# Reordered loads, products and first stage, a third buffer for x, and a shorter verdict in a signed graph-attention kernel

### What does this kernel compute?

```python
def reference(x, adj, W, a):            # x 4096x128, adj 4096x4096, fp32
    m, v = mean(x, 1), var(x, 1)
    h = maximum((x - m) / sqrt(v + 1e-5), 0)
    hw = h @ W
    pos, neg = (adj > 0), (adj < 0)
    h_plus, h_minus = pos @ hw, neg @ hw
    e_plus = leaky_relu(h_plus @ a1 + h_minus @ a2, 0.2)
    e_minus = leaky_relu(h_minus @ a1 + h_plus @ a2, 0.2)
    scores = where(adj > 0, e_plus[None, :], -9e15)
    scores = where(adj < 0, e_minus[None, :], scores)
    return x + (softmax(scores, axis=1) * adj) @ hw
```

### Which lines change?

- On TensorE and ScalarE the first stage's steps come in another order, and GpSimd normalizes a fourth group (7) in ScalarE's place. Four of the eight projections to hw come ahead of the last spreading of u.
- `LOADS` and `PRODUCTS` are new orders. Kind "d" is a score load of two tiles by two columns of blocks, and replaces b02 and b03 in row 0. Products begin 00 10 20 21 01 11 and no longer 10 00 01 21 20 11; the last six are 25 35 46 36 57 24 and no longer 47 25 35 36 46 27.
- Row 0's "s" pieces are scored all first halves before all second halves. `VECTOR_ORDER` and `G_BEFORE_CHUNK` follow.
- A kind "m" (`SCORED_STAGE`) is supported by the code, but no load uses it.
- x for outputs has three buffers.
- An output's transposes wait for `product_posted`, the sum alone, and no longer for `group_posted`, which comes after Z and its inverse.
- The verdict (`judge`) is five instructions ahead of the last output's, and no longer ten behind it.

```diff
-SLOTS, EVACUATED, AHEAD = 8, 4, 2
+SLOTS, EVACUATED, AHEAD, OUTS = 8, 4, 2, 3
...
 LOADS = """
-s241:0 k00:1 b02:2 b03:3 s141:4 k01:5 s042:6 s041:7 s040:2 s043:3 l10:6 s143:7 k11:2 s142:3 s242:6
-s140:4 k12:1 s243:5 b13:7 l20:3 l21:4 l30:7 k22:0 l32:4 l31:6 s240:3 s360:5 k23:2 k34:7 s460:3 l52:6
-s362:4 l40:5 l41:0 l42:1 b35:5 k33:4 l43:0 k44:5 l51:1 k45:0 l50:3 l54:4 s462:2 l65:1 k56:3 l53:2
-b57:6 l61:4 k55:7 k67:6 l64:5 l60:2 l70:4 l63:2 l72:1 l74:7 l03:1 l73:0 k66:4 l62:0 l71:7 l75:0
-l13:5 l76:2 l02:0 k77:2 l06:7 l15:4 l04:6 l27:7 l07:0 l16:3 l05:6 l25:2 l17:1 l37:4 l24:6 l14:0
-l26:3 l46:1 l35:0 l57:5 l36:4 l47:3
+s040:0 k00:1 k01:2 s042:3 d022:4 d020:5 s041:6 s043:7 s143:4 l20:5 b13:0 l10:3 k12:6 s140:1 k23:7
+s141:4 s142:3 l21:0 k11:5 s241:1 k34:0 s243:4 l30:3 s240:1 s242:2 k22:4 l31:5 l32:1 b35:3 l41:2
+l40:5 l42:1 d362:4 k44:6 k33:3 b57:1 d360:4 l43:5 l50:2 d462:4 l51:5 l52:3 k45:7 l53:4 d460:5 l54:2
+k56:5 l63:3 k55:2 l60:1 l61:4 l64:6 k67:1 l62:4 k66:3 l16:4 l73:7 l74:2 l70:7 l65:6 l72:2 l71:6
+l75:7 l76:2 l37:6 k77:2 l14:7 l04:5 l17:2 l02:5 l24:3 l26:4 l03:5 l07:0 l05:5 l13:6 l06:1 l25:2
+l15:7 l47:5 l27:1 l35:0 l46:5 l36:4 l57:7
 """
 PRODUCTS = """
-10 00 01 21 20 11 30 31 32 22 12 40 41 42 43 33 23 51 50 52 54 34 44 53 61 60 65 55 72 45 70 73 74
-62 64 63 75 76 71 66 67 06 02 56 04 77 03 15 05 07 16 17 14 13 37 26 24 57 47 25 35 36 46 27
+00 10 20 21 01 11 30 31 32 22 12 42 40 41 43 33 23 51 50 52 54 53 44 60 61 63 62 45 55 73 64 74 65
+70 72 71 76 75 56 77 04 66 16 02 34 03 37 67 17 14 05 06 07 47 26 15 13 27 25 35 46 36 57 24
 """
 VECTOR_ORDER = """
-SSSSSSSS SSSSSSSS ELSGLSLS PLLSLSSS SSSSSSSE SSGLSSSP LLSLSLSL PSLSPLLS LSELSGLS LSPLLSLP SLSPLLSL
-SLSLSELS GLSLSPLL SLPSLSPL LSLSELSG LSLLSLSL PLSLPSLS PLLSLPEL GLLLLLPL LPLLPLLP LSSLLLLL PLLLLLLP
-ELGLLSLS LLPELGLL LPLLOLPL LPLLLPLL PLLPOLPL LLLLPLLO LLLLLLPL LPOLLLPL LLPLLPOL PLLLLLPL LPOOPO
+SSSSSSSS SSSSSSSS ELLSGSLS SPLLSLPS SSSLSSLS LSSESSGS SSSPLLSL PSLSPLSL SLSELSGL SLSPLLSL PSLSPLLS
+LSLSLSEL SGLSLSPL LSLPLSSP LLSLSELS GLSLSLSL SLSLLPEL GPLLSLSL LLSSLLLP LLPLLPLL PLLPLLPL LPELGLLL
+LLLSSLLL PELGPLLL PLLPOLPL LPLLLPLL PLLPLLPL LPLLOLPL LLLLLLPL LPOLPLLL LLPLLOLP LLPLLLPL LPOLPLOO
+PO
 """
-G_BEFORE_CHUNK = (1, 6, 17, 29, 39, 51, 75, 81)
+G_BEFORE_CHUNK = (2, 9, 17, 29, 39, 47, 69, 79)
...
+        elif load.kind == "d":
+            self.tiles, self.start, self.width = (load.tile + half,), load.column, 2
...
-    pieces.sort(key=lambda p: (p.load.row, p.load.n, p.half))
+    pieces.sort(key=lambda p: (p.load.row, (1, p.half) if p.load.row == 0 and p.load.kind == "s" else (0, 0),
+                               p.load.n, p.half))
...
+                if output.number + OUTS - 1 < QUADS:
+                    load_x_again(outputs[output.number + OUTS - 1])
...
-        NORM_POOL = (1, 3, 6)
...
+        NORM_POOL = (1, 3, 6, 7)
...
             copy_hT(0)
+            normalize(2, range(0, 2))
             root(1)
             copy_u(0)
             copy_hT(1)
-            normalize(2)
+            normalize(2, range(2, GRP))
             copy_u(1)
             copy_hT(2)
             copy_hT(3)
             normalize(4)
             copy_u(2)
+            copy_u(3)
+            copy_hw(0)
+            copy_hw(1)
+            normalize(5)
             copy_hT(4)
-            normalize(5)
-            copy_u(3)
             copy_hT(5)
             copy_u(4)
-            normalize(7)
             copy_u(5)
             copy_hT(6)
+            copy_u(6)
+            copy_hw(2)
             copy_hT(7)
-            copy_u(6)
+            copy_hw(3)
             copy_u(7)
             act.wait_ge(warm_ready, 2)
             nc.scalar.activation(warm[:, 1:2], warm[:, 0:1], ACT.Exp)
-            for g in range(NG):
+            for g in range(4, NG):
...
             widen_u(0)
             transpose_xn(1)
+            widen_u(1)
             transpose_xn(2)
-            widen_u(1)
             transpose_xn(3)
             widen_u(2)
+            widen_u(3)
             project(0)
+            project(1)
             transpose_xn(4)
-            widen_u(3)
-            project(1)
             transpose_xn(5)
             widen_u(4)
+            widen_u(5)
             transpose_xn(6)
-            widen_u(5)
+            widen_u(6)
+            project(2)
+            project(3)
             transpose_xn(7)
-            widen_u(6)
             widen_u(7)
-            for g in range(2, NG):
+            for g in range(4, NG):
...
-                    pe.wait_ge(group_posted, stage.group.n + 1)
+                    pe.wait_ge(product_posted, stage.group.n + 1)
...
-                    nc.vector.tensor_copy(all_T, product)
+                    nc.vector.tensor_copy(all_T, product).then_inc(product_posted, 1)
                     done = nc.vector.tensor_copy(sums[:, rows, used], mask_sums)
                 else:
-                    nc.vector.tensor_tensor(all_T, product, all_T, ALU.add)
+                    nc.vector.tensor_tensor(all_T, product, all_T, ALU.add).then_inc(product_posted, 1)
...
+            def judge():
+                Z_all, positive = Z[:, :], sums[:, :, ONE_COL]
+                link(nc.vector.tensor_scalar(check[:, 0, :], Z_all, Z_LOW, None, ALU.is_ge))
+                link(nc.vector.scalar_tensor_tensor(check[:, 1, :], Z_all, Z_HIGH, check[:, 0, :], ALU.is_le, ALU.mult))
+                link(nc.vector.scalar_tensor_tensor(check[:, 2, :], positive, 0.0, check[:, 1, :], ALU.is_gt, ALU.is_gt))
+                link(nc.vector.scalar_tensor_tensor(check[:, 3, :], positive, 0.0, check[:, 2, :], ALU.is_ge, ALU.is_le))
+                nc.vector.tensor_reduce(verdict[:, 0:1], check[:, 3, :], AX.X, ALU.max).then_inc(row_bad, 1)
...
+                    output = next(next_stage)
+                    if output.number == QUADS - 1:
+                        judge()
+                    finish(output)
...
-            link(nc.vector.tensor_scalar(check[:, 0, :], Z[:, :], Z_LOW, None, ALU.is_ge))
-            nc.vector.tensor_scalar(check[:, 1, :], Z[:, :], Z_HIGH, None, ALU.is_le)
-            nc.vector.tensor_scalar(check[:, 2, :], sums[:, :, ONE_COL], 0.0, None, ALU.is_gt)
-            link(nc.vector.tensor_scalar(least[:, :], sums[:, :, ONE_COL], 0.0, None, ALU.is_ge))
-            link(nc.vector.tensor_reduce(verdict[:, 0:1], least[:, :], AX.X, ALU.min))
-            nc.vector.tensor_scalar(verdict[:, 1:2], verdict[:, 0:1], 0.5, None, ALU.is_lt)
-            link(nc.vector.tensor_tensor(check[:, 3, :], check[:, 0, :], check[:, 1, :], ALU.mult))
-            link(nc.vector.tensor_tensor(check[:, 0, :], check[:, 2, :], check[:, 3, :], ALU.is_gt))
-            link(nc.vector.tensor_reduce(verdict[:, 0:1], check[:, 0, :], AX.X, ALU.max))
-            nc.vector.tensor_tensor(verdict[:, 2:3], verdict[:, 0:1], verdict[:, 1:2], ALU.max).then_inc(row_bad, 1)
```

More of the change, by code:

```diff
@@ L66 @@
 F_COLS, ONE_COL, F_ONE_COLS, U_COLS, N_COLS = slice(0, 3), 3, slice(0, 4), slice(4, 7), 7
-CHUNK_STAGE, OUTPUT_STAGE = "chunk", "output"
+CHUNK_STAGE, SCORED_STAGE, OUTPUT_STAGE = "chunk", "scored", "output"
 LOADS = """
-s241:0 k00:1 b02:2 b03:3 s141:4 k01:5 s042:6 s041:7 s040:2 s043:3 l10:6 s143:7 k11:2 s142:3 s242:6
-s140:4 k12:1 s243:5 b13:7 l20:3 l21:4 l30:7 k22:0 l32:4 l31:6 s240:3 s360:5 k23:2 k34:7 s460:3 l52:6
-s362:4 l40:5 l41:0 l42:1 b35:5 k33:4 l43:0 k44:5 l51:1 k45:0 l50:3 l54:4 s462:2 l65:1 k56:3 l53:2
@@ L108, in __init__ @@
         self.kind, self.row, self.column = text[0], int(text[1]), int(text[2])
-        self.tile = int(text[3]) if self.kind == "s" else 0
+        self.tile = int(text[3]) if self.kind in "sd" else 0
         self.before = None
         self.last_stage = self.last_piece = None
[L113 to L117, removed]
 class Piece:
@@ L124, in __init__ @@
         self.load, self.half = load, half
-        if load.kind != "s":
+        if load.kind in "kb":
             self.tiles, self.start, self.width = (2 * half, 2 * half + 1), load.column, 1
-        elif load.column == 6:
-            self.tiles, self.start, self.width = (load.tile + half,), 6, 2
+        elif load.kind == "d":
+            self.tiles, self.start, self.width = (load.tile + half,), load.column, 2
         else:
@@ L154, in schedule @@
         load.use = load.before.use + 1 if load.before else 0
-    pieces = [Piece(load, half) for load in loads if load.kind != "l" for half in range(2)]
-    pieces.sort(key=lambda p: (p.load.row, p.load.n, p.half))
+    pieces = [Piece(load, half) for load in loads if load.kind not in "lm" for half in range(2)]
+    pieces.sort(key=lambda p: (p.load.row, (1, p.half) if p.load.row == 0 and p.load.kind == "s" else (0, 0),
+                               p.load.n, p.half))
     starts = [sorted({p.start for p in pieces if p.load.row == q}) for q in range(quads)]
@@ L165, in schedule @@
     block_of = {(load.row, load.column): load for load in loads if load.kind in "kl"}
+    scored_of = {(load.row, load.column): load for load in loads if load.kind == "m"}
```

(124 more changed lines are left out.)

### Where does the old version spend its time?

How to read it: one execution, slowest core, us unless ns; L and a number is a source line. 1 busy time by engine, 2 the same in 40 slices (tenths; PEclk the granted TensorE clock), 3 DMA queues, 4 the chain that set the end, 5 groups by cost and what they waited for, 6 DMA issues and landing times.

```text
span 409.0 us, 7992 instructions
## 1 busy us (share of the span) xinstructions
PE 358.4 (88%) x2966; PEld 289.3 (71%) x2966; DVE 306.5 (75%) x617; ACT 300.6 (73%) x357; POOL 47.9 (12%) x90
## 2 busy tenths in 40 slices
PE   0486882299999999999999999999999999999991
PEld 0253772178878878888888888888888878788870
DVE  4849689989999999999756754776666565666674
ACT  1477672358878888988988888989786969696950
POOL 0820360310120030300200000211000000000000
PEclk9989887589999999999999999999999999999996
DMA  8996987889988988988666666666576867810103
GB/s 223 407 401 221 353 302 265 301 276 347 319 262 267 359 273 272 321 271 278 207 207 207 207 205 208 208 208 209 182 255 205 254 209 253 252 37 20 35 1 103
DMA packets 80309, 96.00 MB, mean 235 GB/s; under 512 B 3344, under 2 KB 65936, under 8 KB 80272
## 3 DMA queue, kind: packets, MB, share of 16 engines
q1 hardware_dynamic: 79840, 95.43, 70.4%
q10 hardware_dynamic: 432, 0.07, 0.1%
HBM read 93.39 MB, written 2.10 MB: 233 GB/s over the span
## 4 chain that ended last, share of the span: by engine, by line
PE 51%; issue 39%; ACT 4%; DVE 3%; POOL 2%; POOLq 0%; DVEq 0%
PE ps L676 25%; PE ps L659 17%; PE ps L689 4%; PE ps L610 2%; PE ps L600 2%; DVE selected L766 2%; ACT product_T L496 1%; ACT high L564 1%; POOL f_parts L465 1%; PE ps L593 1%; ACT hT L507 1%; POOL cols L472 1%; POOL f_rest L468 1%; ACT u_wide L511 1%; ACT L552 0%
## 5 line engine op out<-in xcount | busy, mean ns | idle before, releaser
L775 DVE TENSOR_TENSOR low<-ps,high 128x1024 fp32r<-128x1024 f32 x128 | 156.3, 1222 | 67.8 <-ACT high L564 65.2
L564 ACT ACTIVATE high<-ps 128x1024 fp32r<-128x1024 f32 x128 | 131.0, 1024 | 55.7 <-PE ps L659 55.6
L659 PE MATMUL ps<-ident,slots 128*128 128x128 f32 x1024 | 137.9, 279 | 14.6 <-DMA slots<-in_adj 12.9
L567 ACT ACTIVATE mask<-high 128x1024 int8<-128x1024 f32 x128 | 135.4, 1058 | 4.1
L659 PEld LDWEIGHTS ps<-ident,slots 128*128 128x128 f32 x1024 | 111.0, 141 | 15.2 <-issue 13.0
L676 PE MATMUL ps<-high,G_high 128*128 128x512 f32 x256 | 112.1, 438 | 3.9 <-DVE G_low L830 3.9
L676 PE MATMUL ps<-low,G_high 128*128 128x512 f32 x256 | 102.0, 399 | 0.0
L676 PE MATMUL ps<-high,G_low 128*128 128x512 f32 x256 | 101.8, 398 | 0.0
L766 DVE SCALAR_TENSOR_TENSOR selected<-slots,u_wide 128x512 bf16<-128x512 f32 (+1 forms) x112 | 91.7, 861 | 7.5 <-issue 6.8
L689 PEld LDWEIGHTS ps<-cols,mask 128*128 128x128 fp8e4 x1024 | 34.1, 96 | 37.2 <-issue 34.5
L676 PEld LDWEIGHTS ps<-low,G_high 128*128 128x128 f32 x256 | 48.4, 189 | 11.2
(11 more groups left out here) (84 smaller groups left out, 161.8 us busy)
## 6 DMA issues: line engine op xcount, KB each, us to landing
slots<-in_adj SPq DMA_DIRECT2D x170, 512.0 KB, 5.1
product_T<-in_x SPq DMA_DIRECT2D x4, 512.0 KB, 6.6
x_out<-in_x SPq DMA_DIRECT2D x8, 256.0 KB, 5.6
out<-x_out SPq DMA_DIRECT2D x8, 256.0 KB, 3.1
W_aug<-in_L_gnn_W ACTq DMA_DIRECT2D x1, 64.0 KB, 2.8
a_sb<-in_L_gnn_a ACTq DMA_DIRECT2D x2, 0.5 KB, 4.8
```

Source lines behind the costliest of these rows:

```text
L564: nc.scalar.activation(high[:, s, :], ps[:, pair:pair + 2, :].rearrange("p b n -> p (b n)"), ACT.Copy).then_inc(first_read, 1)
L567: nc.scalar.activation(mask[:, s, :], high[:, s, :].bitcast(FP32), ACT.Sign).then_inc(act_masked, 1)
L659: tr = nc.tensor.transpose(ps[:, pair + j, to:to + P], chunk_block(stage, j, k), ident[:, :])
L775: nc.vector.tensor_tensor(low[:, s, :], ps[:, pair:pair + 2, :].rearrange("p b n -> p (b n)"), high[:, s, :].bitcast(FP32), ALU.subtract). ...
```

### How long did it take before?

| | before |
|---|---|
| median of 3 runs | 410.93 us (410.63 to 412.87) |
| the profiled execution's own time | 410.82 us |
| its span | 409.0 us |
| busy PE / DVE / ACT / POOL | 358.4 / 306.5 / 300.6 / 47.9 us |
| DMA | 96.00 MB, mean 235 GB/s |

### What was expected?

TensorE was taken to bound the kernel from about 84 us on; 5.2 - 0.5 + 1.5 = 6.2 us saved, from 410.9 to 404.7 us, 8 times in 10 between 400.0 and 409.0 us.

### Did it help?

The edit saved 1.1% of the run time.

The changed kernel takes 406.91 us, median of 4 runs (404.57 to 408.98), against 410.78 us before: a ratio of 0.9891 (95% interval 0.9849 to 0.9933), 3.9 us less. Measured again beside other runs of the kernel before, it took 407.43 us against 411.69 us, 0.9888 (0.9859 to 0.9917). Its profiled execution took 406.83 us and spans 405.0 us, 4.0 us less than the span before.

A forecast was written before the change was run, and what follows sets the result against it.

The forecast's parts named there:

- Two more stages in the hole: TensorE's hole before the fifth stage: the new order has six stages not needing G of quad 1, not four; 5.2 us gained.
- Row 1's scores, zero net: VectorE's list: three more subtractions (3.7 us) and a posting, offset by a first stage 2 to 3 us earlier and idle time.
- New waits later: After the hole, VectorE and the transfers must carry a stream running 5 us ahead; 0.5 us taken back.
- The end: Last output: with a third buffer for x and judge's five instructions in between, it starts near 401.9 us; 1.5 us saved.
- The other side: TensorE waits for block 10 and again for G of quad 1; another 8 us hole, about 413 us; slower by over 0.5%: 0.07.

### Why was the prediction right in its direction and over 2 us too high in its gain?

The main cause of the gain: two more product stages of 2.52 us each, 5.04 us, run in the hole in which TensorE had stood. Of this 2.24 us reach the end of the last product's sums, since the stages behind the hole start 1.49 us later and lose another 1.31 us on the way. The second cause is the end: what follows the last sums takes 7.86 us in place of 9.62 us, 1.76 us. Together this is the 4.0 us that the span lost. 404.7 us was forecast, a gain of 6.2 us; 406.91 us was measured, a gain of 3.9 us, inside the range of 400 to 409 us.

**Two more stages in the hole, 5.2 us.** The forecast said that TensorE's hole, in which it waits for the G of quad 1, would have six stages ahead of it and not four, worth 2.6 us each. That held: the hole has six stages ahead of it, and a stage takes 2.52 us, so 5.04 us. What they give is kept, too. A variant of the changed kernel (two of VectorE's subtractions moved behind G of quad 1, 405.9 us) took 416.6 us with the two stages held back until G of quad 1. The last sums came 10.7 us later: 5.0 us for the stages, 2.2 us that were there ahead of the hold, and 3.5 us, mainly because VectorE, which takes its list in order, stood 5.39 us for a stage behind the held ones; TensorE later stood 3.12 us for a subtraction further down that list.

**Row 1's scores, zero net.** This is the step that failed. The forecast let an earlier first stage (2 to 3 us) and idle time of VectorE pay for three more subtractions (3.7 us) and a posting in VectorE's list ahead of row 1's scores. Row 0's scores came even 4.0 us earlier (45.88 against 49.87 us), but the list from them to row 1's took 32.8 us and not 27.5 us, 5.3 us more. 4.8 of them are work of VectorE: 3.4 us are the three subtractions (1.14 us from one start to the next), 0.7 us the posting, and 0.7 us one scoring that took 2.08 us beside GpSimd's G of quad 0, where it had taken 1.40 us before (the others take 1.22 us). The idle time that the forecast counted on absorbed none of it. VectorE had only 1.8 us of it in this list before, 1.5 us of that in a wait for the first product's sums, and that wait grew to 2.06 us. The list kept its length in every kernel with its nine subtractions (32.2 to 32.8 us in four), was 30.6 and 30.9 us with seven, and 27.5 us with six. So G of quad 1 came later and the sums behind the hole started at 85.66 and not at 84.17 us: 5.04 - 1.49 = 3.55 us in place of 5.2 us. Taking two of the subtractions out of that list alone started the stream 2.06 us earlier and ended the last sums 1.33 us earlier (405.9 us, against 406.9 and 407.4 us). It was partly luck that this step did not miss by more. Of the 4.0 us at row 0's scores about 1 us is the clock: between two executions with the granted clock at 1.00 from 12 to 46 us, one with the old first stage and one with the new, it is 3.0 us (47.52 against 44.54 us), while the clock of the kernel before was 0.72 between 22 and 28 us and 0.79 between 38 and 46 us.

**New waits later, 0.5 us.** 1.3 us went: 0.5 us in the eighth stage, which took 3.00 us in place of 2.53 us while the granted clock was still low (0.65 between 82 and 89 us), 0.6 us up to the 41st stage in short waits (2.5 us for VectorE, against 1.8 us for VectorE and GpSimd before), and 0.2 us at the outputs. The direction was right and the size too small.

**The end, 1.5 us.** 1.76 us, as forecast. With the end's three edits undone the kernel took 409.4 us, and the output waited 3.16 us for x again.

**The other side.** The forecast feared that block 10, now the twelfth load, would stall TensorE. It did wait 2.02 us for it at 47.67 us, ahead of its first product, but G of quad 0 let that product start only at 51.12 us, so the wait cost nothing.

What the forecast did not see is that the gain hangs on two parts that are worth nothing alone. With only the new orders and the end, and the old first stage, the kernel took 411.2 us (411.1 before), so the new orders alone took back what the end gives. With only the new first stage and the end, and the old orders, it took 409.1 us, the end's gain. The new first stage makes the last part of u later (4.0 us after the part before it and not 0.9 us), which stops VectorE in the old order of scoring for 5.24 us, and frees TensorE earlier, which cuts the way from row 0's maximum to its scores from 3.54 to 1.80 us. Only with all first halves of row 0 scored ahead of all second halves does the first cost little (VectorE stands 2.03 us for the last part) and the second count. This is read from the traces; the order of scoring was not undone alone. By the traces the two stages (5.0 us) less the longer list (5.3 us) come to nothing, and the 4.0 us by which row 0's scores come earlier, the clock's share included, are about what is left behind the hole.

How much of the about 4 us between the medians with and without the new first stage is its own stays open: the profiled executions show 1.9 us at the last sums (399.06 against 397.14 us), with the granted clock between 28 and 38 us at 1.00 without it and 0.83 with it, and 4.5 us (399.06 against 394.54 us) between the two in which it was 1.00 from 12 to 46 us.

### What carries over to other kernels?

Work that is moved into a stall of one engine also enters the in-order list of the engine that ends the stall; add the busy time of each step to that list, and let idle time pay for it only where the list has idle time (here 1.8 of 27.5 us), before the moved work is counted as gained. Work that is held out of a stall can cost more than its own time where another engine's in-order list stands behind it, as the held stages showed. And where one engine's order is changed, judge it together with the order of the engine that uses its results: here neither gained anything alone.

### What did the runs show of the hardware?

TensorE's granted clock falls and returns within the first stage in some executions and not in others. The same code, 28 to 38 us, in the changed kernel and in the kernel with its end undone (columns as above):

```profile
28.00:38.00 10.00, 8.63 (x36) 5.14 (x36) 6.20 (x12) 5.04 (x11) 3.23 (x4) 0.83 0.78 304
```

```profile
28.00:38.00 10.00, 8.55 (x48) 5.96 (x49) 6.95 (x13) 6.26 (x13) 4.43 (x7) 1.00 0.79 308
```

Two spreadings of u took 3.17 us in the first and 1.98 us in the second:

```profile
28.30 3.17 PE L617 MATMUL ps<-hT,wa_wide 128*128 128x512 f32 x4
```

```profile
28.52 1.98 PE L618 MATMUL ps<-hT,wa_wide 128*128 128x512 f32 x4
```

TensorE had stood idle for 1.84 us just before, in both executions alike. Row 0's scores came at 45.88 and at 44.54 us. When the changed kernel was measured again they came at 46.77 us, though its granted clock reads 1.00 throughout from 12 to 46 us: there the matmuls themselves were slower earlier on, the two spreadings at 23.11 us for example took 3.07 us, against 1.98 us for the same two in the first execution. So the durations have to be read beside the clock. Part of the spread of several us between executions arises here; only one execution of each kernel was profiled, so how much is not shown. The lower level, 1.2 GHz, came after stretches in which TensorE had gaps; with the two stages held back the clock was 0.50 throughout the hole from 70 to 82 us, with no matmul at all. The Trainium skill (Advanced Engine Details and Errata, Clock Domains) has the array's clock gated to 1.2 GHz when idle; the traces agree.

VectorE's scoring slows down while GpSimd makes G. In the changed kernel:

```profile
79.37 1.06 POOL L466 TENSOR_TENSOR G_quad<-hw,f_quad 128x512 f32<-128x512 f32 x1 [23.14 <-ACT f_quad L590]
...
79.45 1.52 DVE L793 SCALAR_TENSOR_TENSOR selected<-slots,u_wide 128x512 bf16<-128x512 f32 x1
...
80.91 0.68 DVE L793 SCALAR_TENSOR_TENSOR selected<-slots,u_wide 128x512 bf16<-128x512 f32 x1
```

The same instruction took 1.52 us beside GpSimd's and 0.68 us after it, and this lies on the way to G of quad 1. The Trainium skill (GPSIMD Engine Reference, Specifications) says that GpSimd shares its SBUF interfaces with VectorE and that instructions with two SBUF inputs contend; the scoring has two, and the trace agrees.
